# Four result slots with turn 14 in slot 5, the head's products between the last halves, and one raw unit less loaded at the diagonal layer's beginning

## What was changed

The staging slots become 16, 17, 18 and 5: turns 0 to 13 and 15 go round the first three from turn 0 on, and turn 14 has slot 5 for itself. Slot 18 held the next image's raw unit 14 before; that unit now goes to slot 15 and is loaded behind half 5, so that one unit and not two is loaded at the layer's beginning. The first shifted rows of the next image lie in slots 4, 2 and 3 (5, 4 and 3 before): they are issued for unit 0 behind half 27, for unit 2 behind half 29 and for unit 1 behind half 31, where before they were issued for units 0, 1 and 2 behind halves 25, 27 and 29. The head's products stand behind halves 29, 30 and 31. ACT waits for the store of turn 14 before it evicts unit 5 of the next layer 0. All arithmetic stays.

```diff
@@ -10,8 +10,8 @@
 K = 4
 HALVES = 2 * UNITS
 SLOTS = 25
-RAW_SLOTS = (20, 21, 22, 23, 24, *range(6, UNITS - 1), 18, 19)
-FIRST_SLOTS = (5, 4, 3, *(16, 17, 15) * 4)
+RAW_SLOTS = (20, 21, 22, 23, 24, *range(6, UNITS), 19)
+FIRST_SLOTS = (4, 2, 3, *(16, 17, 18) * 4)
 PAD = 4
 WP = 518
 LEAN = 3
@@ -24,11 +24,13 @@
 RING = 3
 RING_SLOTS = (16, 17, 18)
 CAPTURE_SLOTS = (21, 22, 19)
-STAGE_SLOTS = (16, 17, 15)
+STAGE_SLOTS = (16, 17, 18, 5)
 STAGES = len(STAGE_SLOTS)
-TURN_STAGE = (0, 1, 0, 2, 1, 0, 2, 1, 0, 2, 1, 0, 2, 1, 0, 2)
+TURN_STAGE = (0, 1, 2, 0, 1, 2, 0, 1, 2, 0, 1, 2, 0, 1, 3, 2)
 EARLY = (4, 2, 3, 1, 0)
 EARLY_AT = (1, 3, 5, 7, 9)
+FIRST_ORDER = (0, 2, 1)
+MEAN_AFTER, VARIANCE_AFTER, LOGITS_AFTER = 29, 30, 31
 ARRIVAL = (15, 14, 13, 12, 11, 10, 9, 8, 7, 6, 5)
 BUFS = 4
 LAST = 3
@@ -333,9 +335,9 @@
                             capture(img, layer)
                     end_rows(img, layer)
                 for turn in range(UNITS):
-                    if 12 <= turn < 12 + RING:
+                    if turn >= UNITS - RING:
                         with sp.If(img < N_IMG - 1):
-                            first_rows(img + 1, turn - 12)
+                            first_rows(img + 1, FIRST_ORDER[turn - (UNITS - RING)])
                     store(img, turn)
                     if turn == EDGE_AFTER // 2:
                         store_edges(img)
@@ -499,23 +501,24 @@
                 pool.wait_ge(evicted, level)
                 for n, u in enumerate([UNITS - 1, 0, 1, *range(UNITS - 2, 1, -1)]):
                     level_unit(img, n, u)
-                    if n in (2, 3):
+                    if n == 2:
                         with pool.If(img < N_IMG - 1):
-                            load_after(img, ARRIVAL[n - 2], LAST - 1, HALVES - 1)
+                            load_after(img, ARRIVAL[0], LAST - 1, HALVES - 1)
                 with pool.If(img < N_IMG - 1):
                     level = pool.to_reg(img + 1)
                     pool.wait_ge(filled, 1)
                     pool.wait_ge(edge_kept, level)
-                    for i, u in enumerate(ARRIVAL[2:]):
+                    for i, u in enumerate(ARRIVAL[1:]):
                         load_after(img, u, LAST, 2 * ORDER.index(native(0, u) - 1) + 1)
-                        if i >= 1:
-                            reflect_raw(img + 1, ARRIVAL[i - 1])
+                        if i >= 2:
+                            reflect_raw(img + 1, ARRIVAL[i - 2])
                     first_rows(img + 1, 0)
-                    first_rows(img + 1, 1)
-                    first_rows(img + 1, 2)
                     for u in ARRIVAL[-3:]:
                         reflect_raw(img + 1, u)
+                    first_rows(img + 1, 2)
                 inverse_root(layer_level(img + 1, 0))
+                with pool.If(img < N_IMG - 1):
+                    first_rows(img + 1, 1)
 
         @block.scalar
         def _(act):
@@ -589,6 +592,11 @@
                         act.wait_ge(filled, 1)
                         act.wait_ge(capture_upper, level)
                     for n in range(HALVES):
+                        if layer == 0 and n == 2 * STAGE_SLOTS[3]:
+                            with act.If(img > 0):
+                                level = act.to_reg(img * (out_uses(3) * DMA))
+                                act.wait_ge(filled, 1)
+                                act.wait_ge(x_out[3], level)
                         evict_half(img, layer, n)
                 level = act.to_reg(img + 1)
                 act.wait_ge(filled, 1)
@@ -607,7 +615,7 @@
                                 level = act.to_reg(img * (out_uses(b) * DMA))
                                 act.wait_ge(filled, 1)
                                 act.wait_ge(x_out[b], level)
-                    if n == 2 * TURN_STAGE.index(2):
+                    if n == 2 * TURN_STAGE.index(3):
                         level = act.to_reg(img + 1)
                         act.wait_ge(filled, 1)
                         act.wait_ge(edge_kept, level)
@@ -1055,9 +1063,12 @@
                     diagonal_half(img, n)
                     if n == EDGE_AFTER:
                         edge_columns(img)
-                raw_group_mean(img + 1)
-                variance(img + 1)
-                routing_logits(img + 1)
+                    if n == MEAN_AFTER:
+                        raw_group_mean(img + 1)
+                    if n == VARIANCE_AFTER:
+                        variance(img + 1)
+                    if n == LOGITS_AFTER:
+                        routing_logits(img + 1)
                 keep_busy(psum[:, 3, 1, P:P + EXPERT_COLS], IDLE_HEAD)
                 pe.wait_ge(weights_done, layer_level(img + 1, 0))
                 flat_square(0)
```

## The computation

```python
def _gn(v, G=8, eps=1e-5):
    B_, C_, H_, W_ = v.shape
    g = v.reshape(B_, G, C_ // G, H_, W_)
    m = jnp.mean(g, axis=(2, 3, 4), keepdims=True)
    s = jnp.var(g, axis=(2, 3, 4), keepdims=True)
    return ((g - m) / jnp.sqrt(s + eps)).reshape(v.shape)

# inside _L0_conv_ref: reflect padding, one mixed kernel per image
pooled = x.mean(axis=(2, 3))
routing = jax.nn.softmax(pooled @ fc_w.T + fc_b, axis=1)
kernels = jnp.einsum('bn,noihw->boihw', routing, w_experts)

# inside _L3_conv_ref: taps on the diagonal of a 5 x 5 kernel, zero padding 2
kernel = filter_w[..., :, None] * jnp.eye(k, dtype=filter_w.dtype)

x = x + _L0_conv_ref(_gn(x), L0_conv_w_experts, L0_conv_bias, L0_conv_fc_w, L0_conv_fc_b)
x = x + _L1_conv_ref(_gn(x), L1_conv_weight)
x = x + _L2_conv_ref(_gn(x), L2_conv_weight)
x = x + _L3_conv_ref(_gn(x), L3_conv_filter_w)
```

## Where the time went without the edit

| what | value |
|---|---|
| time, median of three | 3106.68 us |
| the profiled execution: its own time, its span | 3114.29 us, 3112.3 us |
| TensorE (PE) busy | 2889.4 us, 93% |
| VectorE (DVE), ACT, GpSimd (POOL) busy | 48%, 37%, 22% |
| granted TensorE clock, mean of the span | 0.98 of full speed |
| chain that ended last | PE 81%, DMA 10% (of it stores of `out` 8%), ACT 3%, issue 3% |
| PE idle before diagonal products, until ACT's eviction (L557) | 68.6 us, 40 times |
| ACT idle before diagonal evictions, until a store of `out` landed | 180.2 us, 48 times |
| DMA moved | 687.24 MB, mean 221 GB/s |

### One profiled run, no edit

How to read it: one execution, slowest core, us unless ns; L and a number is a source line. 1 busy time by engine, 2 the same in 40 slices (tenths; PEclk the granted TensorE clock), 3 DMA queues, 4 the chain that set the end, 5 groups by cost and what they waited for, 6 DMA issues and landing times.

```text
span 3112.3 us, 122291 instructions
## 1 busy us (share of the span) xinstructions
PE 2889.4 (93%) x51934; PEld 1348.1 (43%) x51934; DVE 1488.0 (48%) x2704; ACT 1160.7 (37%) x1147; POOL 688.0 (22%) x2122
## 2 busy tenths in 40 slices
PE   2999979999899998999989998899988999899999
PEld 0354334543245533455434553345333455334553
DVE  6554445544455444554445454454544545445441
ACT  0443334433344343333433334333343333434334
POOL 2221212212122121222212222222122221222111
PEclk9999999999899998999989999999999999999999
DMA  7777597775977758777597686877768776787645
GB/s 292 211 202 198 174 341 196 205 207 189 316 192 205 213 205 304 191 190 223 225 295 190 183 228 249 273 191 189 200 275 253 193 189 191 300 253 190 172 118 219
DMA packets 115292, 687.24 MB, mean 221 GB/s; under 512 B 30976, under 2 KB 31616, under 8 KB 34048
## 3 DMA queue, kind: packets, MB, share of 16 engines
q0 software_dynamic: 56320, 339.54, 36.6%
q1 hardware_dynamic: 58368, 339.40, 35.6%
HBM read 136.95 MB, written 134.49 MB: 87 GB/s over the span
## 4 chain that ended last, share of the span: by engine, by line
PE 81%; DMA 10%; ACT 3%; issue 3%; DVE 2%; POOL 1%; SPq 0%; DVEq 0%; ACTq 0%; POOLq 0%
PE psum L892 71%; DMA out<-image 8%; PE psum L921 8%; ACT image L557 2%; PE psum L1002 2%; DMA image<-x 1%; DVE stats L673 1%; ACT image L533 1%; PE psum L938 0%; PE psum L1011 0%; PE psum L983 0%; DMA image<-image 0%; POOL image L459 0%; POOL root L383 0%; DVE agg L703 0%
## 5 line engine op out<-in xcount | busy, mean ns | idle before, releaser
L892 PE MATMUL psum<-image,square_w 64*32 64x512 f32 x40960 | 2223.3, 591 | 4.8 <-issue 3.3
L892 PEld LDWEIGHTS psum<-image,square_w 64*32 64x32 f32 x40960 | 1034.8, 106 | 1164.6 <-issue 1157.0
L541 ACT ACTIVATE image<-psum,square_offset 128x1024 f32<-128x1024 f32 x720 | 803.3, 1116 | 1412.2 <-PE psum L892 1275.0
L660 DVE BATCH_NORM_STATS2 stats<-image 128x6 f32<-128x512 f32 x720 | 499.4, 694 | 1020.6 <-ACT image L541 1007.9
L921 PE MATMUL psum<-image,diagonal_w 64*32 64x512 f32 x8192 | 486.4, 618 | 78.9 <-ACT image L557 68.6
L422 POOL DMA_DIRECT2D image<-image x360 | 178.5, 496 | 1459.6 <-PE psum L892 827.9
L661 DVE BATCH_NORM_STATS2 stats<-image 128x6 f32<-128x512 f32 x720 | 487.1, 676 | 0.0
L643 DVE BATCH_NORM_STATS2 raw_stats<-image 128x6 f32<-128x512 f32 x512 | 313.7, 679 | 240.7 <-DMA image<-x 227.4
L557 ACT ACTIVATE image<-psum,offset 128x1024 f32<-128x1024 f32 x232 | 252.5, 1112 | 368.2 <-PE psum L921 188.0
L921 PEld LDWEIGHTS psum<-image,diagonal_w 64*32 64x32 f32 x8192 | 169.0, 110 | 379.0 <-issue 243.9
L424 POOL DMA_DIRECT2D image<-image x360 | 177.2, 492 | 20.3 <-issue 18.1
(11 more groups left out here) (91 smaller groups left out, 544.1 us busy)
## 6 DMA issues: line engine op xcount, KB each, us to landing
image<-image SPq DMA_DIRECT2D x752, 259.0 KB, 5.2
image<-image POOLq DMA_DIRECT2D x744, 259.0 KB, 5.2
image<-x POOLq DMA_DIRECT2D x128, 1036.0 KB, 11.3
out<-image SPq DMA_DIRECT2D x128, 1024.0 KB, 12.2
image<-image POOLq DMA_DIRECT2D x16, 194.2 KB, 3.9
image<-image SPq DMA_DIRECT2D x16, 194.2 KB, 5.5
image<-image POOLq DMA_DIRECT2D x32, 64.8 KB, 4.5
image<-image SPq DMA_DIRECT2D x16, 64.8 KB, 6.3
```

Source lines behind the costliest of these rows:

```text
L541: nc.scalar.activation(image[:, u, 2 * m:2 * m + 2, at:at + W], psum[:, n % 4, :, :], ACT.Identity, bias=square_offset[:, :], scale=1.0).t ...
L660: nc.vector.bn_stats(stats[:, u, 2 * m, :], image[:, u, 2 * m, at:at + W])
L892: last = nc.tensor.matmul(psum[Q * cg:Q * cg + Q, n % 4, h, :], *p[t], start=(t == 0), stop=(t == taps(layer) - 1), tile_position=(SIDE * ...
```

## Expected

TensorE bounds the whole span, but stores bound each diagonal layer's end. With 2.9 us from the aggregate on and raw units 2 to 4 us earlier, about 5.7 us for each of eight images, 45 us: 3062 us, between 3036 and 3088.

## Timing with the edit

Change in run time: -0.36%.

The changed kernel takes 3094.31 us (median of 15 runs, 3088.53 to 3102.71), the kernel before 3105.14 us beside it. The ratio is 0.9964, with a 95% interval of 0.9955 to 0.9973: faster by some 11 us, a quarter of the 45 us that were forecast. The profiled execution has a span of 3098.4 us, against 3112.3 us.

A forecast was written before the change was run, and what follows sets the result against it.

The forecast's parts named there:

- The waits that were to go: At the diagonal layer's end: half 31 stood 3.85 us behind a store-bound eviction, the last evictions behind another store; both go.
- From the exponential to the new weights: In the head at the diagonal layer's end: this stretch was counted as 3.67 us, within the 5.3 us that should remain.
- The term of the sum that was too large: From the aggregate on, two halves, three small products and 5.3 us give about 10.8 us against 13.7: 2.9 us saved.
- the forecast 2 to 4: Raw units should land 2 to 4 us earlier, as the first rows no longer compete with the last load.
- The strongest way to the other side: Layer 0 waits for first rows issued later, queued behind stores, by more than is saved: 3125 us; slower by over 0.3%: 0.04.

## Afterwards

### Why the prediction was wrong

**The way was right, the size wrong by a factor of four.** 45 us were forecast and 11 came.

**The waits that were to go went.** The argument was that half 31 and the last evictions stand behind stores, and that a slot of its own for turn 14 removes both waits. At the boundary that was read both are gone; over the whole kernel ACT's idle until stores fell from 180.2 to 93.6 us, and TensorE's until diagonal evictions from 68.6 to 43.0 us. From the exponential to the new weights it took 3.67 us, as forecast. The three rotating slots alone, without slot 5, with the first rows issued as before and the products behind half 31, gave a ratio of 1.0001 (0.9989 to 1.0014). With slot 5 and the later rows added it was 0.9986 (0.9973 to 0.9998), and with the products between the halves as well 0.9964. So slot 5 is not shown to bring the gain by itself.

**The term of the sum that was too large: from the aggregate to layer 0.** From the aggregate's end it was put at 10.8 us against 13.7 before, a gain of 2.9 us an image. Measured from the aggregate's beginning over seven images it went from 14.8 to 13.2 us, a gain of 1.7. Two things were off. The boundary that was read had 15.6 us where the mean of its kernel is 14.8; and each half was counted as taking about 2.1 us, but half 30, behind TensorE's new idle, took 3.01 us at a granted clock of 0.62, and half 31 took 2.26. The aggregate itself came 2.3 us sooner, inside the forecast 2 to 4, but mostly not for the reason given, that the first rows no longer compete with the last load: with the three slots and the load of one unit moved, and the first rows left where they were, it already came 1.5 us sooner. With this the diagonal layer with its head gained 4.0 us an image and not 5.7. The sum also counted eight images, where only seven have a next one whose layer 0 can begin sooner.

**The step that failed: the sum ended where layer 0 began.** It took for granted that what layer 0 needs is there when its weights are. The square layers then took 298.8 us an image in place of 296.2, with 15.5 us of idle until row transfers in the whole kernel (1.1 before). For the profiled executions the account closes: seven images gain 4.0 us up to layer 0 (27.7), the last image's end 2.7, the first diagonal layer begins 1.7 us sooner, and the square layers lose seven times 2.6 (18.2): 13.9 us, which is what the spans differ by. The strongest way to the other side had named this very wait but was left out of the sum, though the full DMA engines stood in the rows.

**The main cause: the first rows of the next layer 0 land when the traffic of the stores lets them, and the change takes none of that traffic away.** The last of these rows landed 89.3 us behind the diagonal layer's beginning before, and 90.4 us in the changed kernel, whose layer 0 begins at 82.6 us and wants them about 5.7 us later. In the kernels that kept the whole stores they landed at 88.6 to 90.5 us, whenever layer 0 began. So what was gained ahead of layer 0 came back as waits for rows. With the head's products put back behind half 31 layer 0 began 2.1 us sooner than in the changed kernel, and the kernel took 3103.2 us; with the last raw unit's statistics left out it began 4.5 us sooner, and the kernel took 3104.2 us, where the changed one took 3094.3. With three quarters of the last four stores left out and nothing else altered the rows landed at 83.1 us, the changed kernel took 3081.5 us, and its idle until rows fell from 15.5 to 0.6 us. A kernel with the rows in the order of use and the last statistics left out fell by the same cut from 3093.4 to 3040.4 us: there the sooner beginning was kept.

**A second part of it is the order.** The change issues unit 1's rows last, behind half 31. With rows in the order of their use the kernel took 3085.1 us and the idle until rows was 4.7 us, with not a byte less to move. With the cut stores the late order left 0.6 us of idle, so it matters only behind the whole stores.

**What stays open.** Whether the rows are late by the load on all DMA engines or by SyncE's queue is shown only in shares. The cut stores let GpSimd's part of unit 3's rows, issued at the same time, land after 5.7 us in place of 9.8, and let SyncE issue its part 6.5 us sooner. No run moved rows off SyncE's queue or ahead of the stores in it, so that fewer bytes are the only remedy is not shown. The DMA engines' share was 0.93 up to layer 0's beginning, but 0.73 in the 20 us behind it and 0.62 in the longest wait, so they were not full all the way. That the last raw unit lands late because the engines are full is argued from the windows; the cut stores took bytes away only in the last few us before it lands, and the aggregate came no sooner (69.9 against 69.4 us). With the products between the halves and behind half 31 the last rows land at the same time (90.4 and 90.5 us); why the kernel is then 9 us faster by the medians with them between, and not equally fast, isn't taken apart.

### What to carry to other kernels

When the next stage's inputs come by DMA behind other traffic, time saved on the chain of compute is lent and not given: continue the sum past the stage, until its transfers have caught up, and compare the time of one whole period before and after. Ask of every transfer that a change issues later when its reader will want it, and issue them in the order of use. A quick test of such a bound is to cut some bytes, with all waits and the order kept, and to note when the transfers land that the next stage wants. Look first at who waits for the cut transfer itself. Here SyncE and GpSimd wait for the stores of turns 12, 13 and 15 before they issue the rows of units 3, 4 and 5, and ACT for that of turn 14. But in the kernel that the cut made 53 us faster all but 0.2 us of TensorE's waits for rows had been for units 1, 2 and 3, and the store of turn 12 had landed at 73.0 us, well ahead of the issue of unit 3's rows (84.7 us on GpSimd). And cut each queue's bytes in a run of its own, or the test doesn't tell a queue from the engines.

### What the runs showed of the hardware

A wait for rows costs more than its length. With the last raw unit's statistics left out the square layers took 7.6 us an image more than in the kernel before, 53 us in all, with 38.4 us of idle until rows. In the changed kernel's longest wait TensorE stood idle for 6.9 us, and the granted clock was at 0.77 of full speed in the wait and 0.72 in the 6.4 us behind it (three windows, columns as above):

```profile
1961.00:1966.70 5.70, 5.70 (x120) 2.33 (x120) 0.32 (x2) 1.11 (x1) 0.00 (x0) 1.00 0.87 270
1966.70:1973.60 6.90, 0.01 (x1) 0.01 (x1) 2.47 (x4) 1.11 (x1) 1.29 (x4) 0.77 0.62 174
1973.60:1980.00 6.40, 6.38 (x88) 2.13 (x96) 0.42 (x1) 1.11 (x1) 0.00 (x0) 0.72 0.41 96
```

Single products there took up to 1059 ns where the median is 590. The means of the windows are mixtures of the two levels, 1.2 and 2.4 GHz. The Trainium skill, "TensorE: Matmul & The Clock Gate", section "What's actually happening", says that the array's default state is the throttled one and that activity releases it; these windows agree, and so does the half that took 3.01 us behind 2.97 us of idle, at a granted clock of 0.62.

An engine can be held up while it issues. SyncE needed 2.15 us for the last store and 1.58 and 3.73 us for its part of unit 1's rows at that boundary, behind its earlier stores, and 0.56 us for the same kind of transfer later. GpSimd issued its part of the same rows at the same time in 0.54 and 0.49 us, so it was SyncE alone that was held up (timeline of the changed kernel):

```profile
1956.15 1.58 SPq L272 DMA_DIRECT2D image<-image  x1
1956.94 0.54 POOL L424 DMA_DIRECT2D image<-image  x1 [1.97 <-PE psum L929]
1957.48 0.49 POOL L426 DMA_DIRECT2D image<-image  x1
1957.78 3.73 SPq L274 DMA_DIRECT2D image<-image  x1
...
1961.83 2.15 SPq L306 DMA_DIRECT2D out<-image  x1
1973.62 1.96 PE L900 MATMUL psum<-image,square_w 64*32 64x512 f32 x16 [6.91 <-DMA image<-image]
1974.24 0.56 SPq L272 DMA_DIRECT2D image<-image  x1
```
